# Cross-attention: value batches of two key tiles back to back, with other lags behind the scores

**Profiler page.** One profiled execution on the slowest core, in us unless ns is written; L12 is line 12 of the kernel. 1 busy time (PEld: TensorE's weight loads), 2 busy tenths in 40 slices (PEclk: granted clock), 3 DMA queues, 4 the chain that ended last, 5 costly groups with the idle time before them and its releaser, 6 DMA issues.

```text
span 1025.2 us, 15410 instructions
## 1 busy us (share of the span) xinstructions
PE 901.1 (88%) x6022; PEld 219.9 (21%) x6022; DVE 794.8 (78%) x963; ACT 811.0 (79%) x890; POOL 63.7 (6%) x108
## 2 busy tenths in 40 slices
PE   6899964999999999999999999999999999937996
PEld 3522222111111111111111111111111111104442
DVE  5745468779788989888888888888988888856455
ACT  3278832999999999999999999999999999911221
POOL 3011200000000000000000000000000000000000
PEclk9999985899999999999999999999999999967998
DMA  5743423811221131122112212211311111130900
GB/s 205 122 125 107 142 75 86 215 40 33 72 63 33 36 90 57 33 67 67 33 33 85 65 33 65 57 44 33 100 47 36 33 36 50 33 110 7 222 0 20
DMA packets 28271, 72.00 MB, mean 70 GB/s; under 512 B 9930, under 2 KB 13770, under 8 KB 26900
## 3 DMA queue, kind: packets, MB, share of 16 engines
q0 software_dynamic: 7872, 40.59, 13.1%
q1 hardware_dynamic: 15012, 25.99, 9.9%
q10 hardware_dynamic: 5312, 4.41, 1.5%
HBM read 58.41 MB, written 11.38 MB: 68 GB/s over the span
## 4 chain that ended last, share of the span: by engine, by line
PE 46%; ACT 31%; issue 11%; DVE 5%; DMA 4%; SPq 2%; ACTq 0%; DVEq 0%
ACT ring L316 31%; PE ps L286 18%; PE ps L258 18%; PE ps L892 4%; PE ps L903 2%; DVE dens L506 1%; PE ps L252 1%; DMA b_k<-in_b_k 1%; DMA kst_self<-kscr_self 1%; DMA dens<-oev 1%; SPq L482 1%; SPq L355 1%; PE ps L524 1%; DVE xn L551 0%; PE ps L516 0%
## 5 line engine op out<-in xcount | busy, mean ns | idle before, releaser
L316 ACT ACTIVATE ring<-ps 128x1024 f32<-128x1024 f32 (+1 forms) x832 | 769.7, 1057 | 64.2 <-PE ps L258 63.7
L286 PE MATMUL ps<-ring,vx_cross 128*9 128x512 f32 x3008 | 394.4, 596 | 0.5 <-ACT ring L316 0.5
L258 PE MATMUL ps<-region_q,region_k 52*128 52x512 bf16 x1632 | 299.9, 388 | 60.9 <-ACT ring L316 18.1
L258 PEld LDWEIGHTS ps<-region_q,region_k 52*128 52x128 bf16 x1632 | 71.8, 93 | 499.9 <-ACT ring L316 448.9
L334 DVE SCALAR_TENSOR_TENSOR lane<-lane,region_q 128x1024 f32<-128x1024 f32 x129 | 158.0, 1225 | 4.4
L324 DVE TENSOR_SCALAR region_q<-ps 128x1024 int32<-128x1024 f32 x64 | 78.4, 1225 | 85.5 <-PE ps L258 85.5
L334 DVE SCALAR_TENSOR_TENSOR bound_queries<-bound_queries,region_q 128x1024 f32<-128x1024 f32 x63 | 77.2, 1225 | 2.2
L286 PEld LDWEIGHTS ps<-ring,vx_cross 128*9 128x9 f32 x3008 | 44.8, 88 | 96.8 <-issue 81.1
L981 ACT ACTIVATE ring<-ps 128x512 f32<-128x512 f32 (+1 forms) x28 | 16.6, 596 | 52.9 <-PE ps L892 52.9
L892 PE MATMUL ps<-xT,region_m 128*128 128x512 f32 (+1 forms) x112 | 54.2, 609 | 1.3 <-DVE wT L1159 1.3
L286 PE MATMUL ps<-ring,vx_self 128*9 128x512 f32 (+3 forms) x384 | 55.4, 494 | 0.0
(11 more groups left out here) (154 smaller groups left out, 566.1 us busy)
## 6 DMA issues: line engine op xcount, KB each, us to landing
kst_self<-in_mask POOLq DMA_DIRECT2D x32, 400.5 KB, 3.5
yn<-in_mask POOLq DMA_DIRECT2D x24, 400.5 KB, 3.5
kscr_cross<-region_k POOLq DMA_DIRECT2D x24, 204.0 KB, 3.4
region_k<-kscr_cross SPq DMA_DIRECT2D x16, 306.0 KB
kTscr<-region_m POOLq DMA_DIRECT2D x8, 408.0 KB, 4.6
region_k<-kscr_cross SPq DMA_DIRECT2D x16, 204.0 KB
region_m<-in_mask POOLq DMA_DIRECT2D x1, 3202.0 KB, 19.1
yn<-in_mask POOLq DMA_DIRECT2D x8, 398.5 KB, 5.9
```

Of the source, the lines that this page charges most:

```text
L258: last = pe.matmul(ps[:, 2 * (k % SLOTS) + a, at:at + m], kst[n][rows, (p % 2) * pl.width + kt * P:(p % 2) * pl.width + (kt + 1) * P], qs[ ...
L286: ins = pe.matmul(ps[row:row + VW, 6 + p % 2, q0 - x * BANK:BANK], head, weights, start=piece == first if not pl.causal else kt == 0, stop ...
L316: act.activation(out, banks, ACT.Exp).then_inc(exped, 1)
```

**Timings so far.**

| what | value |
|---|---|
| device time, median of 3 (lowest to highest) | 1024.44 us (1023.2 to 1025.14) |
| the profiled execution: device time, span | 1027.01 us, 1025.2 us |
| PE busy | 901.1 us (88%) |
| ScalarE (ACT) busy | 811.0 us (79%) |
| VectorE (DVE) busy | 794.8 us (78%) |
| ACT L316, exponentials, x832 | 769.7 us busy, 1057 ns each; idle before them 64.2 us |
| PE L286, values from the ring in cross-attention, x3008 | 394.4 us busy, 596 ns each |
| PE L258, scores, x1632 | 299.9 us busy, 388 ns each |
| share of the chain that ended last | PE 46%, ACT 31%, issue 11%, DVE 5% |

**Task.**

```python
q = split_heads(query @ Wq.T + bq)                 # 16 heads x 1024 x 8
k = split_heads(key @ Wk.T + bk)                   # 16 heads x 6404 x 8
v = split_heads(value @ Wv.T + bv)
scores = einsum('bhqd,bhkd->bhqk', q, k) / sqrt(8)
scores = scores + mask * -1e9
weights = softmax(scores, axis=-1)
ctx = einsum('bhqk,bhkd->bhqd', weights, v)        # then @ Wo.T + bo
```

**Change tried.** The VectorE batches' lag goes from 13 to 19 steps, the ScalarE batches' from 4 to 3, and in cross-attention batches 2j and 2j+1 (two key tiles, four steps of ScalarE) become due together, three steps behind the last of the four. No batch is due later than the last step of the last pair plus the lag. Self-attention keeps its order.

```diff
-SHARED_LAG = 13
+SHARED_LAG = 19
...
-        due = lambda p, b: p * self.n + b[-1] + (SHARED_LAG if b[-1] in self.shared else lag)
-        self.order = sorted(((due(p, b), p, i) for p in range(PAIRS) for i, b in enumerate(self.batches)))
+        self.due = []
+        for i, b in enumerate(self.batches):
+            if b[-1] in self.shared:
+                self.due.append(b[-1] + SHARED_LAG)
+            elif causal:
+                self.due.append(b[-1] + lag)
+            else:
+                self.due.append(self.acts[min(4 * (i // 2) + 3, len(self.acts) - 1)] + lag)
+        self.order = sorted((min(p * self.n + due, PAIRS * self.n + lag), p, i) for p in range(PAIRS) for i, due in enumerate(self.due))
...
-CROSS = Plan("cross", NC_, 4, False, SHARED_TILES)
+CROSS = Plan("cross", NC_, 3, False, SHARED_TILES)
```

**Forecast.** ScalarE was taken to bound undisturbed cross-attention, 0.915 us an exponential. Losses of 9.4 us a pair, scaled to 8.3, against 3.9 before gave net 4.4 x 8 = 35 us more: 1060 us, range 1040 to 1075.

**Effect.** Slower: a run takes 3.1% more time than it did.

The changed kernel takes 1056.87 us (median of 4, 1054.97 to 1057.66) where the kernel before takes 1024.79 us (4 runs): ratio 1.0312, 95% interval 1.0293 to 1.0331, so 32 us slower.

What follows compares the result with a forecast made beforehand.

Steps and rivals of the forecast that it cites:

- What sets the pace: Undisturbed cross-attention: ScalarE sets the pace, 0.915 us an exponential; all the change could win is about 31 us.
- Five starved doubles: Double batches at steps 41, 54, 67, 80 and 93, with a VectorE step in the slots: 5 x 1.0 us a pair.
- Plain doubles: Double value batches with three exponentials waiting: ScalarE almost lives through them, under 0.1 us lost, counted at 0.07 us each.
- Doubles just ahead of a VectorE step: Two double value batches in each head pair, placed just before a VectorE step: 0.4 us lost at each.
- The four VectorE batches between doubles: VectorE's value batches in each head pair, lying between double batches: 0.5 us lost at each.
- the turn of the pair: Change from one head pair to the next in cross-attention: 0.3 us lost per pair.
- 19 others: The remaining items of the per-pair count in cross-attention: 19 at 0.07 us each.
- The sum: All losses of one head pair in the changed kernel: 9.4 us, scaled to 8.3; net 4.4 x 8 = 35 us more.
- the prediction's own count: The same way of counting applied to the kernel before: 4.4 us a pair, where 3.9 was taken as lost.
- The later VectorE batches change 1 us: Term beside the net 35 us: later VectorE batches and a slightly shorter tail together change 1 us.
- The other side: Doubles drain faster or TensorE has a lead, so only former VectorE-value batch collisions vanish: 1015 us; chance of faster 0.09.

**Why the prediction was right.**

The prediction said 1060 us, 1040 to 1075; the kernel takes 1056.87 us, against 1024.79 before. The main cause is as it said. A double value batch, two key tiles of values back to back, keeps TensorE away from the scores for 1.84 us. Mostly three exponentials wait for ScalarE by then, one in each score slot. Where one of the three slots holds a step of VectorE's, only two wait: ScalarE runs out and idles 0.87 us, about 1.0 us with the overlap of neighbours that is lost. It happens at five of the 23 double batches of each head pair. With only those five split into single batches again, the kernel took 1023.38 us in place of 1056.87.

- **What sets the pace.** The prediction took ScalarE for the limit of undisturbed cross-attention, 0.915 us an exponential. Right: with value batches single and only the VectorE batches later, it ran 108 exponentials in 100.40 us without a visible idle time. (That is 0.93 us each; about 0.015 us stay lost somewhere.) TensorE was busy 43 us less in the changed kernel, and in none of the runs did double batches make it faster.
- **Five starved doubles, 1.0 us each.** Right in place and size: five idle times of 0.87 us in each pair, 12 exponentials apart, plus the overlap. An exponential takes 1.02 us alone and the next starts 0.92 us after it in a dense run (22.22 us for 24: (22.22 - 1.05) / 23), so each break costs some 0.1 us beside its idle time. The Trainium skill, "ScalarE: Activation LUTs", section "What ACT_TABLE_LOAD costs", gives 186 ns + 0.833 ns an element for an ACTIVATE with immediate scale and bias and an overlap of about 93 ns for neighbours: as an estimate 1.04 us alone and 0.95 us in a row for 1024 columns. The trace is close, and a little faster when dense.
- **Plain doubles nearly free, 0.07 us each.** Right only far from VectorE's steps, where two doubles in a row start 3.73 us apart, against 2 x 1.83 us for the single ones. All 18 doubles that do not starve ScalarE cost more together: the kernel that kept them, with the five split, took 1023.38 us, and the one with single batches and the same late VectorE batches 1000.66. That is 22.7 us for 144 of them, 0.16 us each (with the lag of the remaining ring batches, 3 or 4 steps, in it). So the double batches cost 56 us in all, 33 by the five of a pair and 23 by the 18.
- **The smaller terms.** Doubles just ahead of a VectorE step were put at 0.4 us and show 0.17 us of idle time, 0.3 with the overlap. The four VectorE batches between doubles were put at 0.5 us each; two show 0.28 us, 0.4 with the overlap, and the two at steps 9 and 35 none. The 0.3 us at the turn of the pair does not show as idle time. The "19 others" were 16: there are 23 doubles in a pair, five starved and two just ahead of a VectorE step.
- **The sum, and some luck.** A pair takes 93.86 us, and 94 exponentials at 0.915 us take 86.0, so 7.9 us are lost where the sum had 9.4. A pair before took 90.35 us, so 4.35 us were lost there, and the prediction's own count had 4.4. It did not trust that count: it read 3.9 us from 209 exponentials in 200 us, too coarse a figure, and scaled the 9.4 down to 8.3. There was nothing to scale, and that this brought it nearer to 7.9 is luck. The net is 3.5 us a pair where 4.4 were forecast, 28 us in eight pairs. The first pairs lose a little more, which makes 29.5 us in this stage of the profiled executions; by the medians it is 32 us, where 35 were forecast.
- **The part that was told wrongly.** "The later VectorE batches change 1 us" holds only as a remainder of the sum, which had struck out all 3.9 us a pair that the kernel before lost. As a part of the change they are worth far more: alone, 19 steps in place of 13 gave 1000.66 us against 1026.19. In the kernel before every VectorE batch ran with a VectorE step in the slots (at steps 3, 29, 54 and 80), at the worst place; at 9, 35, 60 and 86 none does. The change is this gain of 25 us and a loss of some 56 us by the double batches on top of it. Each part had to be priced alone, and the prediction priced only their sum.
- **The other side** was a double batch that drains faster, or a lead of TensorE's: neither was there. Scores start again 1.84 us after the double's start, as in the kernel before, and TensorE has no lead at the starved doubles: in the one taken apart it had waited 0.59 us for a slot just before.

One more run moved the doubles. One step nearer to their exponentials (2 steps behind in place of 3), only two of a pair meet a VectorE step; that took 1043.45 us, where 1035 was expected. The two long idle times are as forecast, and beside them stand six short ones, 0.17 or 0.31 us, where three had been counted. All six are at a VectorE step too: three just ahead of one, and three where the scores before the double go into the slot that VectorE is emptying. What stays open is the step from 4 to 3 in the lag of the ring's batches, which was never run with single batches, and how the 23 us of the 18 other doubles divide among them.

**What to carry to other kernels.**

Count how much work a consumer has in its queue when its producer turns to something else, step by step, and not on average: a turn of 1.84 us cost 0.07 us behind three queued pieces of 0.92 us, and 1.0 us behind two. A slot lent to a second consumer shortens the queue of the first for as long as it passes through, so long turns belong where no lent slot is among them, and a few steps away from one as well. And when a change has two parts, price each alone: here one was worth 25 us and was hidden by the other.

**What the runs showed of the hardware.**

TensorE's batches of four fp32 matmuls (eight records, four quadrants) cost 0.98 us to the next scores when they stand alone and 0.86 us more for each that is joined on: 1.84 us for two, and 1.73 us of ScalarE's idle time in place of 0.87 where a third was joined. I had not expected the idle times to come back alike to 0.01 us from the second pair on: a static order of work with waits on counts runs so evenly that the exact steps can be read off from ScalarE's gaps.
